# Transposes of gathered rows with both operands in the rounded fp32 format

### What is the reference?

```python
X = X_sparse + offsets
fm1 = jnp.sum(fm1_emb[X], axis=1) + bias
fm1 = fm1 + X_dense @ fm1_dense_W.T + fm1_dense_b
E = emb_tables[:, X, :]
A = jnp.transpose(E, (1, 0, 2, 3))
P = A * jnp.swapaxes(A, 1, 2)
fm2 = jnp.einsum('bijd,ij->b', P, mask)[:, None]        # i < j
dnn = A.reshape(A.shape[0], 26 * 26 * 16)
dnn = dnn + jax.nn.relu(X_dense @ dense_W.T + dense_b)
h = jax.nn.relu(_bn(dnn @ W1.T + b1, g1, beta1))        # 256 wide
h = jax.nn.relu(_bn(h @ W2.T + b2, g2, beta2))          # 128 wide
return jax.nn.sigmoid(fm1 + fm2 + h @ Wout.T + bout)
```

### What was edited?

The gather ring is declared in the rounded fp32 format (`gathr`), at the same address as the fp32 tile `gath`, which all other readers keep using. A second identity in the rounded format is copied from the first by GpSimd. The transposes of gathered rows take both operands and the output in the rounded format; those of the tails stay as they were. After the last unit one tile is transposed both ways, VectorE counts the elements that differ and adds the count to the sum; TensorE waits for the count ahead of the logits.

```diff
-        gath = sb("gath", [P, NA, NBT, TROW], f32)
+        with nc.sbuf_tensor("gath", [P, NA, NBT, TROW], f32) as gath:
+            pass
+        gathr = sb("gathr", [P, NA, NBT, TROW], f32r)
...
+            pool.wait_ge(ident_ready, 1)
+            nc.gpsimd.tensor_copy(identr[:], ident[:]).then_inc(ident_ready, 1)
...
+            dve.wait_ge(both_done, 1)
+            link(nc.vector.tensor_copy(product[:, 0, 0:P], xps[2][:, 0:P]))
+            link(nc.vector.tensor_tensor(product[:, 1, 0:P], xps[2][:, P:2 * P], product[:, 0, 0:P], ALU.not_equal))
+            nc.vector.tensor_reduce(differ[:], product[:, 1, 0:P], AX.X, ALU.add).then_inc(differ_done, 1)
+            dve.wait_ge(differ_done, 1)
+            link(nc.vector.tensor_scalar(fin[:, 3, :], fin[:, 3, :], differ[:], None, ALU.add))
             for g in range(2):
                 dve.wait_ge(l2_done, g + 1)
...
-                ins = nc.tensor.matmul(xps[j % NPS][0:w, q * P:(q + 1) * P], rows_of(TILES[kt], g * HALF + q), ident[:],
-                                       start=False, stop=(q == HALF - 1), is_transpose=True, skip_group_check=True)
+                kind, a, b = TILES[kt]
+                out, t = xps[j % NPS][0:w, q * P:(q + 1) * P], g * HALF + q
+                if kind == "field":
+                    ins = nc.tensor.matmul(out.bitcast(f32r), gathr[:, a % NA, t, b * P:(b + 1) * P], identr[:],
+                                           start=False, stop=(q == HALF - 1), is_transpose=True, skip_group_check=True)
+                else:
+                    ins = nc.tensor.matmul(out, tails[:, t, 0:b - a, :].rearrange("p f d -> p (f d)"), ident[:],
+                                           start=False, stop=(q == HALF - 1), is_transpose=True, skip_group_check=True)
...
-            pe.wait_ge(ident_ready, 1)
+            pe.wait_ge(ident_ready, 2)
...
+            pe.wait_ge(lo_done, NU)
+            for i, (part_, eye) in enumerate(((gathr, identr), (gath, ident))):
+                out = xps[2][:, i * P:(i + 1) * P]
+                ins = nc.tensor.matmul(out.bitcast(f32r) if i == 0 else out, part_[:, (F - 1) % NA, 0, 0:P], eye[:],
+                                       start=True, stop=True, is_transpose=True, skip_group_check=True)
+            ins.then_inc(both_done, 1)
             stay_warm(18)
...
+            pe.wait_ge(differ_done, 1)
             for t in range(NBT):
                 nc.tensor.matmul(logits[:, t:t + 1], xd[0:SPLIT_K, t * P:(t + 1) * P],
```

More of the change, by code:

```diff
@@ L176, in recommender @@
         ident = sb("ident", [P, P], f32)
+        identr = sb("identr", [P, P], f32r)
         stats = sb("stats", [P, NHT + 1, 2, 6], f32)
@@ L181, in recommender @@
         warm = sb("warm", [P, 3], f32)
+        differ = sb("differ", [P, 1], f32)
         kept_flat = kept[:].rearrange("p a b c d -> p (a b c d)")
@@ L221, in recommender @@
         prod_done, keep_done, fm1_done = sem("prod_done"), sem("keep_done"), sem("fm1_done")
-        last_done = sem("last_done")
+        last_done, both_done, differ_done = sem("last_done"), sem("both_done"), sem("differ_done")
         step_done, warm_ready, std_done, l2_done, h2_done, logit_done = (
```

### What did one profiled run look like?

How to read it: one execution, slowest core, us unless ns; L and a number is a source line. 1 busy time by engine, 2 the same in 40 slices (tenths; PEclk the granted TensorE clock), 3 DMA queues, 4 the chain that set the end, 5 groups by cost and what they waited for, 6 DMA issues and landing times.

```text
span 387.9 us, 6679 instructions
## 1 busy us (share of the span) xinstructions
PE 369.6 (95%) x2106; PEld 297.6 (77%) x2106; DVE 230.0 (59%) x860; ACT 271.0 (70%) x532; POOL 211.8 (55%) x241
## 2 busy tenths in 40 slices
PE   0688999999999999999999999999999999999996
PEld 0466888888888888888888888888888888888754
DVE  3745454455454555556556656676766777677573
ACT  2986888777878777786777676677767666665423
POOL 5787777777565736757376657366663744000000
PEclk9999999999999999999999999999999999999999
DMA  7877977777565736746465666377565669000000
GB/s 213 263 234 230 308 201 216 194 187 228 176 174 168 204 83 203 213 135 190 137 189 156 179 193 181 83 220 195 154 166 165 147 156 167 5 1 3 0 0 2
DMA packets 22553, 61.23 MB, mean 158 GB/s; under 512 B 4816, under 2 KB 5198, under 8 KB 22520
## 3 DMA queue, kind: packets, MB, share of 16 engines
q0 software_dynamic: 13312, 44.42, 42.3%
q1 hardware_dynamic: 8796, 15.33, 12.9%
q10 hardware_dynamic: 412, 1.07, 1.0%
HBM read 59.98 MB, written 0.83 MB: 157 GB/s over the span
## 4 chain that ended last, share of the span: by engine, by line
PE 88%; ACT 3%; DMA 3%; DVE 2%; POOL 2%; issue 1%; DVEq 0%; ACTq 0%
PE acc L688 59%; PE xps L668 19%; PE xps L643 9%; POOL gath L315 2%; DMA wraw<-w1t 1%; DMA gath<-table,idx 1%; PE xps L730 1%; DVE stats L588 1%; DMA kept<-xs 1%; ACT xps L392 1%; PE xps L739 1%; ACT xhi L401 0%; ACT kept L344 0%; DVE xlo L526 0%; DVE dense L474 0%
## 5 line engine op out<-in xcount | busy, mean ns | idle before, releaser
L315 POOL DMA_INDIRECT gath<-table,idx x208 | 204.9, 985 | 70.5 <-issue 59.1
L526 DVE TENSOR_TENSOR xlo<-xps,xhi 128x512 fp32r<-128x512 f32 (+1 forms) x170 | 117.5, 691 | 141.7 <-ACT xhi L401 141.4
L392 ACT ACTIVATE xps<-xps 128x512 f32<-128x512 f32 (+1 forms) x170 | 99.3, 584 | 89.4 <-PE xps L643 88.5
L668 PE MATMUL xps<-ident,gath 128*128 128x128 f32 x624 | 156.4, 276 | 0.6 <-ACT xps L392 0.6
L688 PE MATMUL acc<-xhi,whi 128*128 128x512 f32 (+1 forms) x340 | 149.1, 438 | 0.0
L688 PE MATMUL acc<-xlo,whi 128*128 128x512 f32 (+1 forms) x340 | 147.9, 435 | 0.0
L688 PE MATMUL acc<-xhi,wlo 128*128 128x512 f32 (+1 forms) x340 | 134.5, 396 | 0.0
L401 ACT CAST xhi<-xps 128x512 fp32r<-128x512 f32 (+1 forms) x170 | 100.8, 593 | 2.4 <-PE xps L668 2.3
L643 PE MATMUL xps<-xd,dense 126*128 126x256 bf16 (+1 forms) x340 | 86.1, 278 | 14.5 <-DVE xd L465 12.0
L668 PEld LDWEIGHTS xps<-ident,gath 128*128 128x128 f32 x624 | 88.9, 143 | 13.2 <-issue 1.5
L688 PEld LDWEIGHTS acc<-xlo,whi 128*128 128x128 f32 (+1 forms) x340 | 64.3, 189 | 19.5 <-issue 0.2
(11 more groups left out here) (60 smaller groups left out, 109.8 us busy)
## 6 DMA issues: line engine op xcount, KB each, us to landing
wraw<-w1t SPq DMA_DIRECT2D x43, 256.0 KB, 3.9
gath<-table,idx POOLq DMA_INDIRECT x208, 3.9
dense<-parts SPq DMA_DIRECT2D x27, 84.0 KB
parts<-dense SPq DMA_DIRECT2D x1, 803.9 KB, 5.2
dense<-d ACTq DMA_DIRECT2D x1, 535.9 KB, 5.2
kept<-d ACTq DMA_DIRECT2D x1, 504.0 KB
kept<-x SPq DMA_DIRECT2D x1, 504.0 KB
dense<-parts SPq DMA_DIRECT2D x3, 47.9 KB
```

Source lines behind the costliest of these rows:

```text
L315: nc.gpsimd.indirect_dma_start(gath[:, f % NA, t, :], None, table, bass.IndirectOffsetOnAxis(ap=idx[:, f, t:t + 1], axis=0)).then_inc(gath ...
L392: nc.scalar.activation(xps[u % NPS][0:w, :], xps[u % NPS][0:w, :], ACT.Relu).then_inc(relu_done, 1)
L526: nc.vector.tensor_tensor(xlo[0:w, u % NXT, :], xps[u % NPS][0:w, :], xhi[0:w, u % NXT, :].bitcast(f32), ALU.subtract).then_inc(lo_done, 1)
L668: ins = nc.tensor.matmul(xps[j % NPS][0:w, q * P:(q + 1) * P], rows_of(TILES[kt], g * HALF + q), ident[:], start=False, stop=(q == HALF - ...
```

### What were the times without the change?

| what | value |
|---|---|
| median of 3 runs | 389.49 us |
| the profiled execution's own time | 389.65 us |
| its span in the trace | 387.9 us |
| granted TensorE clock, mean | 0.998 |
| PE busy (TensorE matmul) | 369.6 us, 95% |
| PEld busy (TensorE weight load) | 297.6 us, 77% |
| ACT busy (ScalarE) | 271.0 us, 70% |
| DVE busy (VectorE) | 230.0 us, 59% |
| POOL busy (GpSimd) | 211.8 us, 55% |
| chain that ended last, share of PE | 88% |
| of it L688 (layer 1), L668 (transposes), L643 (dense) | 59%, 19%, 9% |

### What happened to the run time?

| | before | after |
|---|---|---|
| median | 389.34 us | 379.08 us |
| lowest to highest | 388.43 to 390.11 | 378.71 to 379.56 |
| profiled execution, its span | 389.65, 387.9 us | 378.81, 377.0 us |
| PE busy | 369.6 us | 357.8 us |
| PEld busy | 297.6 us | 277.3 us |

A forecast was written before the change was run, and what follows sets the result against it. TensorE was taken to bound the kernel. Transposes 0 and 1 were to save 17 us, or 8 us if streaming shrank only partly, the comparison adding at most 0.2 us; forecast 374 us, range 366 to 391.

The forecast's parts named there:

- TensorE's stream bounds the kernel, so the distance between starts counts: Through the 170 units TensorE is busy without a gap, so what a transpose takes from its stream counts.
- The rounded format streams at the rate of the layer-1 products: Gathered-row transposes: 0.055 us each at the layer-1 rate; the 624 could give 34 us, about half expected.
- The rival that rounded operands stream slowly at only 128 columns: Each of 624 transposes takes 0.22 us, adding 69 us, to 458 us; slower by over 0.5% had chance 0.16.
- the other one, that transposes stream alike in both formats: Third case: the transposes gain nothing from the format, leaving 389.5 us; within 0.5% had chance 0.18.
- Nothing is kept where a layer-1 product follows: Transposes 2 and 3 of a unit wait for the layer-1 load, some 0.1 us, and stay near 0.11 us.
- Where a dense half follows, the full 0.055 us is kept: Transposes 0 and 1, followed by a short bf16 load, shrink: 2 x 0.055 x 156 units = 17 us.
- the prediction's lower case: At transposes 0 and 1 the format saves only part of the streaming: 8 us instead of 17 us.
- The comparison at the end hides in VectorE's wait: Four VectorE operations, 0.9 us, fit mostly into 0.95 us idle before the last statistics; at most 0.2 us appears.

### Why was the prediction right, and where one term was mis-sized?

The main cause of the measured gain of 10.3 us is that a transpose with both operands in the rounded format streams its 128 columns in half the time, some 0.055 instead of 0.11 us, and that TensorE, which bounds the kernel, keeps a part of this at two of the four transposes of a unit. At the two that a dense half follows it keeps 10.3 / (2 x 156) = 0.033 us each; at the two that a layer-1 product follows it keeps nothing, as that product's weight load takes it. The trace agrees: from the start of a unit's first transpose to the start of its fourth it is 0.72 instead of 0.79 us, and behind that nothing changes; 0.07 us in 156 units are 10.9 us, as much as the span fell.

- **TensorE's stream bounds the kernel, so the distance between starts counts.** Right: the span fell from 387.9 to 377.0 us and the unit from 2.06 to 1.99 us. TensorE's waits for other engines grew by only 1 us in all, from 15.9 to 16.9 us.
- **The rounded format streams at the rate of the layer-1 products, 0.055 instead of 0.11 us a transpose.** Right: the next matmul starts 0.06 us behind a rounded transpose. The rival that rounded operands stream slowly at only 128 columns, with its 458 us, did not happen, and neither did the other one, that transposes stream alike in both formats: the next matmul starts 0.11 us behind an fp32 one.
- **Nothing is kept where a layer-1 product follows, since its weights load for some 0.1 us.** Right, and shown: with only those two transposes rounded the kernel took 389.53 us, 0.9996 of the time before; with only the other two rounded it took 379.10 us, the whole gain. That it is the load was shown by halving it: with 64 instead of 128 weight columns loaded in those two products, which leaves out half of their outputs (all else as in the change), the kernel took 362.58 us. These 16.5 us are 0.054 us for each of the 304 such products behind a rounded transpose, half of the 0.11 us by which such a load holds up the next. The Trainium skill, "TensorE: Matmul & The Clock Gate", section "LDWEIGHTS (loading the stationary operand)", gives a load as the number of columns over 1.2, in ns, which is 107 ns for 128 and 53 ns for 64 columns. For the layer-1 weights the distance between the starts of two loads agrees, 0.11 us behind one of 128 columns and 0.05 us behind one of 64; the profile's durations do not, 190 ns for 128 columns of layer 1 and 99 ns for those of the dense product.
- **Where a dense half follows, the full 0.055 us is kept, 17 us in all.** This term was mis-sized, and it is the step that failed. The measured saving is 0.033 us, so 10.3 us; the prediction's lower case, in which the format saves only a part, had 8 us. The prediction took the short bf16 load (99 against 190 ns) for one that hides in a stream of 0.055 us. In the trace the transpose costs 0.11 - 0.033 us there, about 0.08, and the load of the dense half starts 0.06 us behind the start of the transpose (201.90 against 201.84 us), when its columns are through, where it had started with the fp32 transpose (both at 201.46 us). So it doesn't run under the transpose's columns; what holds it back is not known. The same 0.08 us was seen between two transposes: in a kernel with all four rounded transposes in a row, each further one added (0.46 - 0.22) / 3 = 0.08 us, and with fp32 ones (0.60 - 0.27) / 3 = 0.11 us. In that order the format gave 385.99 - 366.88 = 19.1 us, 0.031 us for each of 624. The same page of the Trainium skill, section "Back-to-back issue gap", gives about 81 ns for a sustained stream of weight load and matmul at 128 columns, against about 56 ns for the matmul alone; the 0.08 us here agree. Whether they are the load or the issue of the pair no run separates: a try with transposes of 64 rows, meant to shorten the stream, took away the overlap of loads altogether (522.72 us) and answers nothing.
- **The comparison at the end hides in VectorE's wait.** Right, though it was sized at 0.9 us and took 1.2. VectorE had waited 0.32 and 0.95 us ahead of the last two statistics, which together hold it: from the last layer-1 product to the end there are 16.3 us in both kernels.
- **The time, 374 us in a range of 366 to 391.** Measured 379.08 us. With the full 17 us the sum is 372.5 us, and the forecast stood 1.5 us above it; the mis-sized term, 17 - 10.3 = 6.7 us, less these 1.5 us is the miss of 5 us. The range was wide and held even the time before.

### What carries over to other kernels?

Where a short matmul is made shorter, look at what is loaded for the matmul behind it. Ahead of a layer-1 product, whose load has 128 columns, the transpose still cost 0.11 us, the time of that load, and not the 0.055 us of its stream; ahead of a dense half or of another transpose it cost 0.08 us. What a shorter stream gives depends on the neighbour in program order, so halve the stream and reorder together: with the four transposes and the two dense halves ahead of all layer-1 products, so that the long load hides behind 256 dense columns, the kernel took 0.9414 of the time before instead of 0.9732; the order alone, with fp32 transposes, gave 0.9901. A cheap test of such a theory is to make the change at one position of the neighbour at a time.

### What did the runs show of the hardware that was not expected?

- A transpose of 64 rows among matmuls of 126 and 128 rows let no load overlap: the next matmul came 0.18 us behind it instead of 0.06, and the kernel went from 379.08 to 522.72 us, although each transpose streamed half as many columns. Where the last tile of the kernel before goes from 128 to 64 rows, at the same 512 columns, the first product comes 0.31 instead of 0.23 us behind the one ahead of it. 64 instead of 128 weight columns of layer 1 did no such harm.
- A further transpose in a row costs 0.08 us in the rounded format although its stream takes 0.055 us.
- The bf16 load of a dense half starts with an fp32 transpose ahead of it (201.46 us) but 0.06 us behind the start of a rounded one (201.84 and 201.90 us), while the longer load of a layer-1 product still starts with the rounded transpose (202.56 us).
- The order of the instructions alone gave 4 us (385.99 against 390.05 us) with fp32 transposes that hid their neighbours' loads by their length; its cause was not isolated.
